# At most three dispatch scatters of a group in flight, counted by three semaphores per group

## The diff under test

Each group's one semaphore becomes three (`FLY = 3`). Scatter number `sent` of a group (0 to 23) counts on semaphore `sent % 3`, and from the fourth on it waits until all earlier ones of the same semaphore have landed, that is the one three before it. The limit begins anew with each group. Those who waited for a whole group now wait for three semaphores, each at a third of the count.

```diff
--- before.py
+++ after.py
@@ -71,6 +71,9 @@
     mean = N * TOPK / E
     usual = mean + mean / 3 * (p ** 0.135 - (1 - p) ** 0.135) / 0.1975
     return most, sorted({min(most, max(H, round((usual + more) / 8) * 8)) for more in (-8, 8, 32)} | {most})
+
+
+FLY = 3
 
 
 USED, UNUSED, LANDED, EXPERT = range(4)
@@ -294,7 +297,7 @@
         s_rk = sem("rank_in_psum")
         s_rkr = sem("rank_read")
         s_pair = sem("slots_ready")
-        s_scat = [sem(f"rows_dispatched{g}") for g in range(G)]
+        s_scat = [[sem(f"rows_dispatched{g}_{i}") for i in range(FLY)] for g in range(G)]
         s_v = sem("vector_chain")
         s_sh = sem("shared_in_psum")
         s_sil = sem("shared_silu_ready")
@@ -451,7 +454,8 @@
             for e in range(FIXED, NW):
                 weights(sp, first(EXPERT, e, e), e)
             for g in range(G):
-                sp.wait_ge(s_scat[g], 16 * TOPK * TG)
+                for landed in s_scat[g]:
+                    sp.wait_ge(landed, 16 * TOPK * TG // FLY)
 
             def loads(e, u):
                 def load(j, rows):
@@ -526,9 +530,12 @@
                 pool.wait_ge(s_pair, 2 * (g + 1))
                 for t in range(TG):
                     for k in range(TOPK):
+                        sent = t * TOPK + k
+                        if sent >= FLY:
+                            pool.wait_ge(s_scat[g][sent % FLY], 16 * (sent // FLY))
                         pool.indirect_dma_start(slots_d, bass.IndirectOffsetOnAxis(sli[:, g % 2, k, t:t + 1], 0),
                                                 ctok[:, g % 2, t, :], None, bounds_check=SLOTS - 1, oob_is_err=False)\
-                            .then_inc(s_scat[g], 16)
+                            .then_inc(s_scat[g][sent % FLY], 16)
 
             pool.wait_ge(s_flags, 4)
             get = notes(pool)
@@ -593,7 +600,8 @@
                         act.wait_ge(s_z, KC * g + c - 1)
                     act.activation(spread[:, c % 2, :], bank[2 + c % 2][:, :], ACT.Copy).then_inc(s_spr, 1)
                 if g >= 2:
-                    act.wait_ge(s_scat[g - 2], 16 * TOPK * TG)
+                    for landed in s_scat[g - 2]:
+                        act.wait_ge(landed, 16 * TOPK * TG // FLY)
                 for t in (0, 2):
                     act.wait_ge(s_cp, TG * g + t + 1)
                     act.activation(ctok[:, g % 2, t, 0:D], bank[COND[t]][:, 0:D], ACT.Copy).then_inc(s_cta, 1)
@@ -802,7 +810,8 @@
                     dve.wait_ge(s_up, DC * g + c + 1)
                     v.tensor_tensor(x1T[:, c, :], xT_g[:, c, :], bank[c][:, :], ALU.add).then_inc(s_x1, 1)
                 if g >= 2:
-                    dve.wait_ge(s_scat[g - 2], 16 * TOPK * TG)
+                    for landed in s_scat[g - 2]:
+                        dve.wait_ge(landed, 16 * TOPK * TG // FLY)
                 for t in (1, 3):
                     dve.wait_ge(s_cp, TG * g + t + 1)
                     v.tensor_copy(ctok[:, g % 2, t, 0:D], bank[COND[t]][:, 0:D]).then_inc(s_ctv, 1)
```

## The computation

```python
x = x + L0_ffn(L0_cond(x, ids0, w0, b0), U, V, W1, b1, W2, b2)
h = x @ W[ids1] + b[ids1]                       # per sequence
scores = softmax(h @ gate_w.T)
topk_w, topk_idx = top_k(scores, 6)             # normed to sum 1
C = 2 * ((A + E - 1) // E)                      # 384 slots per expert; A = 12288, E = 64
buf = zeros(E, C, D).at[se, pos_c].add(where(valid, h[st], 0))
g, u = einsum(buf, w_gate), einsum(buf, w_up)
eo = einsum(silu(g) * u, w_down)
y = zeros_like(h).at[st].add(eo[se, pos_c] * sw * valid)
out = x + y + shared_swiglu(h)
```

## Where the time went without the edit

| what | value |
|---|---|
| median of 3 runs | 521.67 us (520.64 to 525.33) |
| profiled execution, its own time | 523.41 us |
| its span in the profile | 521.5 us |
| TensorE matmul busy | 476.5 us (91%) |
| VectorE busy | 305.1 us (59%) |
| ScalarE busy | 182.5 us (35%) |
| GpSimd busy | 300.7 us (58%) |
| dispatch scatters (line 529) | 96, 97.8 us busy, mean 1019 ns |
| q0, the queue of the indirect DMAs | 30.18 MB, 27.3% of 16 engines' span |
| q1, Sync's queue | 59.28 MB, 37.3% |
| chain that ended last | PE 58%, DMA 18%, issue 9% |

### Its profile

The page is one execution under the profiler, slowest core; times in us unless marked ns, Lnnn a source line. Parts: engine busy times, 40 slices in busy tenths (PEclk is TensorE's granted clock), DMA queues, the critical chain, the costliest instruction groups (busy, mean ns, idle before and its releaser), DMA issues.

```text
span 521.5 us, 10974 instructions
## 1 busy us (share of the span) xinstructions
PE 476.5 (91%) x2505; PEld 354.9 (68%) x2505; DVE 305.1 (59%) x858; ACT 182.5 (35%) x398; POOL 300.7 (58%) x249
## 2 busy tenths in 40 slices
PE   1999999999999999999999999999997999999800
PEld 1636446364456555878898989989896898999700
DVE  6775838648479623644556565656554565666415
ACT  0122212222130111444355454544443454555400
POOL 3101067677777771157767666676657676687820
PEclk9999999999999999999999999999998999999955
DMA  5879969579734894679899999999998997664578
GB/s 145 277 228 343 324 217 315 201 252 312 245 147 164 276 382 134 157 199 261 198 251 268 231 268 236 266 239 255 238 261 203 216 246 185 123 122 65 61 203 301
DMA packets 88350, 117.48 MB, mean 225 GB/s; under 512 B 14592, under 2 KB 74416, under 8 KB 88240
## 3 DMA queue, kind: packets, MB, share of 16 engines
q1 hardware_dynamic: 56416, 59.28, 37.3%
q0 software_dynamic: 21840, 30.18, 27.3%
q10 hardware_dynamic: 9984, 26.74, 16.3%
HBM read 78.88 MB, written 39.16 MB: 226 GB/s over the span
## 4 chain that ended last, share of the span: by engine, by line
PE 58%; DMA 18%; issue 9%; DVE 4%; POOLq 4%; POOL 2%; SPq 2%; ACT 1%; ACTq 0%
PE bank L1222 12%; DMA acc<-OH,sids 10%; PE bank L1154 8%; DMA acc<-sil,sids 6%; PE bank L1073 6%; PE bank L1248 5%; PE bank L1249 5%; PE bank L1002 5%; PE bank L1168 3%; PE bank L1090 3%; PE bank L1185 3%; POOL acc L546 2%; POOLq L549 2%; PE bank L1105 2%; PE bank L1012 1%
## 5 line engine op out<-in xcount | busy, mean ns | idle before, releaser
L546 POOL DMA_INDIRECT acc<-sil,sids x63 | 96.1, 1525 | 61.0 <-issue 27.4
L529 POOL DMA_INDIRECT slot_rows<-ctok,sli x96 | 97.8, 1019 | 57.6 <-DVE sli L753 29.3
L546 POOL DMA_INDIRECT acc<-OH,sids x64 | 97.4, 1522 | 47.9 <-issue 27.7
L964 DVE TENSOR_TENSOR hh<-sg,bank 48x384 f32<-48x384 f32 x64 | 35.6, 556 | 49.4 <-ACT sg L636 45.9
L649 ACT ACTIVATE sil<-bank,wcol 128x256 f32<-128x256 f32 x64 | 29.3, 473 | 50.1 <-PE bank L1249 35.4
L649 ACT ACTIVATE OH<-bank,wcol 128x256 f32<-128x256 f32 x64 | 29.3, 473 | 48.9 <-PE bank L1249 37.6
L634 ACT ACTIVATE sg<-bank 128x384 f32<-128x384 f32 x64 | 31.5, 492 | 40.2 <-PE bank L1222 39.1
L1154 PE MATMUL bank<-cTs,sgus 128*128 128x512 f32 (+1 forms) x96 | 42.3, 593 | 0.5 <-ACT base L577 0.5
L1185 PE MATMUL bank<-ident,cw 128*128 128x128 f32 x276 | 40.8, 273 | 0.6 <-DMA cw<-slot_rows 0.5
L1185 PEld LDWEIGHTS bank<-ident,cw 128*128 128x128 f32 x276 | 34.2, 142 | 8.7 <-issue 2.6
L966 DVE TENSOR_TENSOR hh<-sg,bank 128x384 f32<-128x384 f32 x64 | 35.5, 555 | 2.1
(11 more groups left out here) (252 smaller groups left out, 947.4 us busy)
## 6 DMA issues: line engine op xcount, KB each, us to landing
cw<-in_cW SPq DMA_DIRECT2D x64, 256.0 KB, 4.0
cw<-slot_rows SPq DMA_DIRECT2D x94, 136.0 KB
cw<-in_wblk ACTq DMA_DIRECT2D x12, 496.0 KB
slot_rows<-blank SPq DMA_DIRECT2D x72, 68.0 KB, 4.4
acc<-zrow POOLq DMA_DIRECT2D x2, 2048.0 KB
wb<-in_wblk ACTq DMA_DIRECT2D x6, 496.0 KB, 4.1
bd<-in_wblk ACTq DMA_DIRECT2D x6, 496.0 KB, 4.0
z<-in_wblk ACTq DMA_DIRECT2D x6, 496.0 KB
```

What stands on the lines that cost most here:

```text
L529: pool.indirect_dma_start(slots_d, bass.IndirectOffsetOnAxis(sli[:, g % 2, k, t:t + 1], 0), ctok[:, g % 2, t, :], None, bounds_check=SLOTS ...
L546: pool.indirect_dma_start(acc[u % 2], bass.IndirectOffsetOnAxis(sids[0:rows, u % SR, j:j + 1], 0), yo[u % UE][0:rows, j, :], None, bounds_ ...
L964: v.tensor_tensor(hh[0:FT, u % 2, 1, :], sg[0:FT, 1, :], bank[4][CU:CU + FT, 0:CAP], ALU.mult).then_inc(s_hh, 1)
```

## A guess before measuring

GpSimd's dispatch queue was taken to bound the start of TensorE's expert rows; stretching dispatch from 130.5 to 142 us adds some 11 us, nearly all on the path, giving 532 us, range 523.5 to 544.

## Timing with the edit

Slower: a run takes 5.0% more time than it did.

The changed kernel took 547.62 us (546.57 to 552.13, 10 runs) against 522.70 us (518.55 to 525.33, 10 runs) of the kernel before, measured beside it. The medians lie 24.9 us apart; the ratio is 1.050, 95% interval 1.0459 to 1.0541. Forecast were 532 us, with 523.5 to 544 as the range.

A forecast was written before the change was run, and what follows sets the result against it.

The forecast's parts named there:

- the end of the dispatch decides: GpSimd's scatter queue: its end gates Sync's expert-row loads and TensorE's first rows, so a late dispatch is paid nearly in full.
- half a microsecond of slack: At TensorE's turn of expert 0's rows, 203.94 us, both paths arrive together, with about half a microsecond to spare.
- groups 0 and 1 are absorbed by only some 4 us: GpSimd's slot waits ahead of groups 1 and 2, 3.01 and 1.31 us, hide only that much of earlier slowness.
- quiet traffic makes no stall: Scatters landing within 3.84 us of their start stall nothing; 46 scatters outside full traffic take about 1.31 us each.
- the period in full traffic: GpSimd's scatters under nearly full DMA traffic: landing 4.6 to 5.1 us, period 1.5 to 1.7 us, 50 scatters in 80 us.
- 142 were forecast: GpSimd's whole dispatch in us: 80 in full traffic, 60 for the other scatters, 2 for long ones, instead of 130.5.

## Afterwards

### Why the forecast had the direction right and the size wrong

The cause. With three scatters in flight GpSimd waits for landings while Sync loads weights through the same DMA engines. In the changed kernel those stalls add up to 25.7 us over the four groups of scatters; the 4.3 us that GpSimd formerly waited for slot numbers absorb a part. The last of the 96 scatters starts 20.9 us later, TensorE's first expert rows come 20.3 us later (224.24 instead of 203.94 us), and the time is 24.9 us longer. Six in flight took it back: 526.2 us beside 524.8 of the kernel before. With the limit kept at three and the weights of experts 4 to 15 cut to one row, the last group's stalls fell from 11.3 to 0.5 us and the time to 536.65 us, 13.4 us above the kernel without the limit and with the same cut. For groups 0 and 1 no run took the loads away; there the stalls only coincide with Sync's loads of the sequence matrices.

- That the end of the dispatch decides, with half a microsecond of slack, was right: the last scatter came 20.9 us later and TensorE's first rows 20.3 us, so 0.6 us was absorbed. Over the kernels with the limit at six, at four, at three in some groups and at three in all, the time went roughly by the start of the last scatter: 195.93 us gave +1.4 us (not to be told from none), 202.85 gave +9.1, 206.44 +11.8, 208.35 +11.0, and 217.31 +24.9, against 196.40 us before; with the cut weights, 207.28 us gave 13.4 us more than 195.15 us did. That 208.35 us cost no more than 206.44 lies within the intervals, and fits the clock told below.
- That groups 0 and 1 are absorbed by only some 4 us was right: with the limit in these two groups alone they stalled by 15.8 us, the last scatter came 12.0 us late and the kernel took 535.25 us, 11.0 us more.
- That quiet traffic makes no stall was right: in the quiet stretch, group 2, most scatters left every 1.28 us even with the limit, its stalls were 1.0 us in all, and at the end of the dispatch a landing took 2.44 us. By the Trainium skill, "DMA: Bandwidth & Descriptors", section "Anatomy of one DMA — SWDGE (gpsimd) path", such a transfer costs about 2.0 us fixed and its bytes at 436 GB/s, an estimate of 2.3 us for 139 KB; the trace agrees in quiet traffic and not in full.
- The step that failed is the period in full traffic. The forecast put a landing there at 4.6 to 5.1 us, divided it by three, and so had a scatter leave every 1.5 to 1.7 us and 50 of them in some 80 us of full traffic. The stretches in which GpSimd stalled were in fact 79.6 us long together (73.96 to 99.85, 107.57 to 129.64 and 176.46 to 208.10 us), and in the last of them the 16 landings were 4.96 us on average. But only 42 scatters left in the three, one every 1.90 us, and in the last one every 1.98 us, where a third of 4.96 is 1.65. The eight that did not fit took some 10 us more behind them: the dispatch, from the first start to the end of the last instruction, took 152.2 us, where 142 were forecast and 130.5 was the time before.
- Why a third of the landing is too little shows in that last stretch. Its landings are uneven:

```profile
DMA to landing us min/median/max: 2.8/5.7/6.5
```

A long landing stalls GpSimd, but a short one gives nothing back: the five scatters from 183.59 to 188.93 us left every 1.28 to 1.49 us, though landings there were as short as 2.8 us. And after a stall GpSimd doesn't go on at once: from the landing at 205.46 us to the next start at 206.25 lie 0.78 us. Four such restarts, 0.64 to 0.79 us each, lie on the chain of waits from 176.46 to 206.25 us, 3.0 us in sum. At the worst place, from 199.15 to 206.25 us, three scatters took 7.1 us, 2.37 us each. How the excess divides between unevenness and restarts no run took apart.
- A second, smaller term was left out: TensorE, idle for 9.4 us ahead of the first rows, came back at the lower clock, which cost 2.1 us. It is shown below.
- What might have been blamed and was not the cause: the waits and semaphores as such (with six in flight, 72 waits on six semaphores per group cost nothing that shows), and the reuse of the token buffer. The latter did become a wait in the changed kernel, as its waits between 60 and 235 us show (us in total, times, longest):

```profile
POOL slot_rows L536 <- DMA slot_rows<-ctok,sli: 37.8, 48, 3.6
...
ACT ctok L607 <- DMA slot_rows<-ctok,sli: 21.4, 2, 11.4
...
DVE ctok L817 <- DMA slot_rows<-ctok,sli: 10.6, 2, 6.0
```

It held up the front, so that the last group's slots were ready at 170.7 instead of 159.8 us; but GpSimd came to that group only at 176.46 us, so this delay lay off the path. With the limit in the last group alone, where nobody waits in this way, the kernel still took 536.61 us, 11.8 us more.

The sum, then: 20.3 us until TensorE's first expert rows, 2.1 us of clock, and 2.5 us that no run took apart. The spans of the two profiled executions lie 23.4 us apart (544.9 and 521.5 us), so only 1.0 us is left there. The limit in the last group alone cost 11.8 us and in groups 0 and 1 alone 11.0 us, 22.8 us together.

### What to carry to other kernels

A limit of n transfers in flight stalls nowhere only if the longest landing under the traffic of that very stretch is below n times the issuing period; here, with six in flight, the median landing of 4.3 us already passed three periods of 1.28 us, the longest of 7.3 us stayed under six, and four still cost 9.1 us. Do not divide an average landing by n: what counts is how far the long ones reach over n periods, as the short ones give nothing back. Add the restart of the waiting engine (mostly 0.78 us from the landing to the next start here), and look whether the engine at the end of the chain will have to restart at a lower clock. If the queue feeds a stage that starts when its last transfer has landed, every stall ahead of it is paid, early ones too, less the time for which the queue would have been idle anyway (4.3 us here).

### What the runs showed of the hardware

The time from the start of one indirect scatter of 139 KB to its landing depends on who else uses the DMA engines. In the last group, whose 24 scatters leave while Sync loads expert weights, the landings (min, median, max) were these with six in flight (12 of the 24 could be timed), then without limit and with 12 experts' weights cut to one row:

```profile
DMA to landing us min/median/max: 2.9/6.0/7.3
```

```profile
DMA to landing us min/median/max: 2.4/2.5/3.6
```

Over all groups of the changed kernel, as far as its trace has them (72 of 96), they were:

```profile
DMA to landing us min/median/max: 2.4/3.1/6.5
```

The Trainium skill says in "DMA: Bandwidth & Descriptors", section "Issuing engines are not separate DMA queues", that DMAs issued by the scalar, sync or gpsimd engine run on the same 16 engines and interleave; the trace agrees, since with Sync's expert weights cut to one row the median landing in the last group was 2.5 us and beside the full loads 6.0 us.

TensorE's clock after the wait. The windows of the changed kernel, with columns as above (busy us of five engines, granted clock, DMA share, GB/s):

```profile
224.00:229.00 5.00, 4.76 (x13) 2.48 (x14) 0.56 (x1) 0.78 (x2) 0.00 (x0) 0.55 0.46 121
229.00:240.00 11.00, 10.13 (x61) 8.53 (x60) 7.23 (x22) 4.72 (x11) 1.00 (x1) 1.00 0.42 104
```

and the stretch of the kernel before with the same work:

```profile
204.00:209.00 5.00, 4.25 (x23) 2.66 (x24) 2.32 (x8) 2.13 (x5) 0.00 (x0) 1.00 0.43 117
```

After 9.4 us of idleness the granted clock was 0.55 in the first stretch (0.5 is the level of 1.2 GHz) and 1.00 after it. Four transposes took 1.09 instead of 0.63 us, and the piece of shared expert work behind them, four matmuls, 3.36 instead of 1.72 us: 2.1 us lost. The limit in the last group alone (first rows at 213.28 us, after 10.2 us of idleness) and four in flight (209.71 us, after 5.9 us) showed the same 1.09 us for the transposes, and 3.43 and 3.02 us for the four matmuls. With the limit in groups 0 and 1 alone TensorE had idled 3.3 us ahead of its first rows, and with the limit and the cut weights 1.4 us; the transposes took 0.63 us and the granted clock was 1.00: no loss.
